# Layer 0 attention: key tiles taken in pairs, and 1024-column exponentials with two banks for sums in the last query tile

## What was changed

The units stay the same; their order, one instruction's width and one bank change.

- **Order on TensorE.** A group's key tiles are cut in pairs (`chunks`; the last one is single where t + 1 is odd). For each pair it issues: the first score of the next pair (of the next group, or tile, at the end), a maximum's scores, the second score, then the values of the pair's two units one behind the other. The turn of the sums stands right behind the first pair's values. The turn of the maxima stands at the end of the second pair of group 6 (of the first, where there is only one).
- **Tile 7.** One exponential of 1024 columns takes a pair (two banks to two places of `pt`), and the sums of odd groups go to bank 2 instead of 6, so that values wait for the copy two groups before.
- **`pt`** is used in turn of four by a running unit number in all tiles; the loops over groups 1 to 4 are written out on TensorE and ScalarE. VectorE keeps its program.

```
+        def score_bank(n, t):
+            return TB[n % 4 if t >= LATE else n % 2]
+        def acc_bank(t, hg):
+            return 2 if t == LATE and hg % 2 else ACCB
+        def chunks(t):
+            return [tuple(range(k, min(k + 2, t + 1))) for k in range(0, t + 1, 2)]
...
             def t_scores(t, hg, kt):
...
+                if t == LATE and hg == 0 and kt in (2, 3):
                     pe.wait_ge(m_free, H0 * ST + MCREDIT)
+                elif n >= 2:
+                    pe.wait_ge(exp_done, n + 1 - (2 if t < LATE or (hg == 0 and kt < 2) else 4))
...
             def values(t, hg, kt):
...
-                    pe.wait_ge(acc_copied, hg + HG0 * t)
+                    pe.wait_ge(acc_copied, HG0 * t + hg - (1 if t == LATE and hg else 0))
...
+                for i, members in enumerate(own):
+                    if i + 1 < len(own):
+                        ahead = [(t, hg, k) for k in own[i + 1]]
+                    elif following(t, hg):
+                        ahead = [(*following(t, hg), k) for k in chunks(following(t, hg)[0])[0]]
+                    else:
+                        ahead = []
+                    share = (4 * i // len(own), -(-4 * (i + 1) // len(own)))
+                    for u in ahead[:1]:
+                        t_scores(*u)
+                    some_maxima(share[0] + 1)
+                    for u in ahead[1:]:
+                        t_scores(*u)
+                    some_maxima(share[1] - 1)
+                    for k in members:
+                        values(t, hg, k)
+                    if i == 0 and (t or hg):
+                        turn(t, hg)
+                    if i + 1 == len(own):
+                        some_maxima(4)
+                    if turns_maxima(t, hg) and i == min(1, len(own) - 1):
+                        m_turn(t + 1)
...
+            def exponentials(t, hg, members):
+                n = unit(t, hg, members[0])
+                if t < LATE or n % 2 or len(members) < 2:
...
+                act.wait_ge(t_filled, n + 2)
+                act.wait_ge(av_done, n + 2 - PT0)
+                b = score_bank(n, t)
+                nc.scalar.activation(pt[:, n % PT0:n % PT0 + 2, :], ps[:, b:b + 2, :], ACT.Exp).then_inc(exp_done, 2)
```

More of the change, by code:

```diff
@@ L514, in t_scores, with values @@
                 last.then_inc(t_filled, 1)
-            def values(t, hg, kt, odd):
-                if kt == 0 and not (t == 0 and isinstance(hg, int) and hg == 0):
-                    pe.wait_ge(acc_copied, hg + HG0 * t)
-                pe.wait_ge(exp_done, unit(t, hg, kt + 1))
+            def values(t, hg, kt):
+                n = unit(t, hg, kt)
+                if kt == 0 and n:
+                    pe.wait_ge(acc_copied, HG0 * t + hg - (1 if t == LATE and hg else 0))
+                pe.wait_ge(exp_done, n + 1)
@@ L521, in values @@
                 for j in range(4):
[L522 to L523 removed]
+                    last = pe.matmul(ps[32 * j:32 * j + 32, acc_bank(t, hg), 0:P], vaug[:, kt, :],
+                                     pt[:, n % PT0, j * P:(j + 1) * P], start=kt == 0, stop=kt == t)
                 last.then_inc(av_done, 1)
[L526 to L557 removed]
@@ new lines, in unit_group, with some_maxima @@
+            def unit_group(t, hg):
+                beside = maxima_beside(t, hg)
+                own = chunks(t)
+                maxima = [lambda j=j: m_scores(beside[0], beside[1] * 4 + j, j) for j in range(4)] if beside else []
+                def some_maxima(upto):
+                    while maxima and 4 - len(maxima) < upto:
+                        maxima.pop(0)()
+                for i, members in enumerate(own):
[20 more added lines that the diff above has]
+                        m_turn(t + 1)
@@ L584, in _ @@
                         stacked(pe, n)
-                groups(pe, t, unit_group)
+                for hg in range(HG0):
+                    unit_group(t, hg)
             turn(ST, 0)
@@ L726, in unit_group @@
+            def unit_group(t, hg):
+                own = chunks(t)
+                for members in own[1:]:
+                    exponentials(t, hg, members)
+                after = (*following(t, hg), chunks(following(t, hg)[0])[0]) if following(t, hg) else None
+                if after:
+                    exponentials(*after[:2], after[2][:1] if t < LATE else after[2])
                 act.wait_ge(av_done, unit(t, hg, t + 1))
-                if not (t == 0 and isinstance(hg, int) and hg == 0):
+                if t or hg:
@@ L728, in unit_group @@
                     act.wait_ge(acc_turned, hg + HG0 * t)
-                nc.scalar.activation(acc_sb[:], ps[:, ACCB, 0:P], ACT.Copy).then_inc(acc_copied, 1)
-                if following:
-                    for k in range(before, lead(nt)):
-                        exponential(nt, nhg, k, nodd)
-            exponential(0, 0, 0, 0)
+                nc.scalar.activation(acc_sb[:], ps[:, acc_bank(t, hg), 0:P], ACT.Copy).then_inc(acc_copied, 1)
+                if after and t < LATE and after[2][1:]:
+                    exponentials(*after[:2], after[2][1:])
@@ L735, in _ @@
+            exponentials(0, 0, (0,))
             for t in range(ST):
-                groups(act, t, unit_group)
+                for hg in range(HG0):
+                    unit_group(t, hg)
                 if t == 1:
```

84 lines of the change are left out of this document (15 added, 69 removed).

## The computation

```
xn = layernorm(x)
q = (xn @ Wq).reshape(b, s, 32, 16)
kv = xn @ Wkv
k, v = kv[..., :16], kv[..., 16:]
scores = einsum('bqhd,bkd->bhqk', q, k) * 16 ** -0.5
scores = where(causal, scores + slopes * (pos_k - pos_q), -inf)
attn = softmax(scores, axis=-1)
out = einsum('bhqk,bkd->bqhd', attn, v).reshape(b, s, 512) @ Wo
x = x + out + ffn0(xn)
```

## Baseline

| | us |
|---|---|
| median of 3 runs | 1791.99 |
| lowest and highest | 1790.95, 1795.12 |
| the profiled execution | 1796.58 |
| its span, first to last instruction | 1794.7 |
| layer 0 attention's units in it (first score to last copy) | 72.0 to 400.8 |

### One profiled run, no edit

The page is one execution under the profiler, slowest core; times in us unless marked ns, Lnnn a source line. Parts: engine busy times, 40 slices in busy tenths (PEclk is TensorE's granted clock), DMA queues, the critical chain, the costliest instruction groups (busy, mean ns, idle before and its releaser), DMA issues. The chain is left out here.

```text
span 1794.7 us, 32844 instructions
## 1 busy us (share of the span) xinstructions
PE 1676.4 (93%) x10959; PEld 1268.4 (71%) x10959; DVE 1119.1 (62%) x1951; ACT 717.3 (40%) x1514; POOL 812.6 (45%) x806
## 2 busy tenths in 40 slices
PE   6769999999789989999989999999999999989999
PEld 4424443338568878878878878878878878867887
DVE  6868877404676666676576576576676676644333
ACT  4425555671145235325325325325415415432221
POOL 4089999100463453354354255255255264234331
PEclk9879999999899999999999999999999999989999
DMA  6540000000210010001001001001001001011101
GB/s 127 61 58 3 2 2 2 2 6 8 69 30 19 13 31 18 13 19 30 7 19 36 1 18 41 0 18 38 2 18 36 7 18 53 1 48 58 49 14 47
DMA packets 36394, 46.70 MB, mean 26 GB/s; under 512 B 12117, under 2 KB 18485, under 8 KB 36261
## 3 DMA queue, kind: packets, MB, share of 16 engines
q1 hardware_dynamic: 36282, 45.11, 10.5%
HBM read 37.56 MB, written 2.10 MB: 22 GB/s over the span
## 5 line engine op out<-in xcount | busy, mean ns | idle before, releaser
L1555 DVE TENSOR_TENSOR ptnl<-ps,ptnh 128x512 fp32r<-128x512 f32 (+1 forms) x320 | 203.6, 637 | 141.3 <-ACT ptnh L1473 135.8
L1473 ACT ACTIVATE ptnh<-ps 128x512 fp32r<-128x512 f32 (+1 forms) x320 | 177.4, 555 | 274.0 <-PE ps L1399 270.8
L71 PE MATMUL ps<-xth,wh 128*128 128x512 f32 (+1 forms) x560 | 225.6, 403 | 5.7 <-POOL wl L2016 4.1
L716 ACT ACTIVATE pt<-ps 128x512 f32<-128x512 f32 x288 | 171.8, 597 | 138.9 <-PE ps L510 81.7
L73 PE MATMUL ps<-xth,wl 128*128 128x512 f32 (+1 forms) x560 | 222.8, 398 | 0.0
L72 PE MATMUL ps<-xtl,wh 128*128 128x512 f32 (+1 forms) x560 | 222.7, 398 | 0.0
L901 DVE TENSOR_REDUCE negm<-ps 128x1 f32<-128x256 f32 (+12 forms) x224 | 178.6, 819 | 55.6 <-PE ps L477 50.6
L1543 DVE TENSOR_REDUCE negm<-ps 128x1 f32<-128x768 f32 (+3 forms) x224 | 183.3, 818 | 35.5 <-PE ps L1377 32.8
L71 PE MATMUL ps<-ptnh,vh 128*128 128x256 f32 x576 | 184.9, 321 | 10.9 <-DVE ptnl L1555 10.4
L73 PE MATMUL ps<-ptnh,vl 128*128 128x256 f32 x576 | 162.1, 281 | 0.0
L72 PE MATMUL ps<-ptnl,vh 128*128 128x256 f32 x576 | 161.6, 280 | 0.0
(11 more groups left out here) (226 smaller groups left out, 3803.2 us busy)
## 6 DMA issues: line engine op xcount, KB each, us to landing
raw<-in_w SPq DMA_DIRECT2D x48, 256.0 KB, 2.6
raw<-in_wo SPq DMA_DIRECT2D x32, 256.0 KB, 2.6
qstack<-qpart SPq DMA_DIRECT2D x40, 128.0 KB, 7.1
raw<-in_gate_main SPq DMA_DIRECT2D x10, 256.0 KB, 2.7
raw<-in_up_main SPq DMA_DIRECT2D x10, 256.0 KB, 2.8
raw<-in_down_main SPq DMA_DIRECT2D x10, 256.0 KB, 2.6
resid<-in_x SPq DMA_DIRECT2D x4, 512.0 KB, 5.1
out<-resid SPq DMA_DIRECT2D x8, 256.0 KB, 2.0
```

What stands on the lines that cost most here:

```text
L71: pe.matmul(out, lh, rh, start=first, stop=False)
L716: nc.scalar.activation(pt[:, at, :], ps[:, TB[at], :], ACT.Exp).then_inc(exp_done, 1)
L1473: nc.scalar.activation(ptnh[:, i % PT_RING, 0:w], ps[:, b, 0:w], ACT.Copy).then_inc(high_ready, 1)
L1555: nc.vector.tensor_tensor(ptnl[:, i % PT_RING, 0:w], ps[:, b, 0:w], ptnh[:, i % PT_RING, 0:w].bitcast(F32), ALU.subtract).then_inc(low_rea ...
```

## On the chip

New time over old: 0.9939, so faster.

| | us |
|---|---|
| kernel before, median of 8 runs on the same chip | 1795.41 (1790.95 to 1798.46) |
| changed kernel, median of 8 runs | 1784.93 (1776.51 to 1789.51) |
| ratio, 95% interval | 0.9939 (0.9922 to 0.9956) |
| span of the profiled execution, before and after | 1794.7 and 1784.4 |
| layer 0 attention in it, before and after | 328.8 and 326.5 |

A forecast was written before the change was run, and what follows sets the result against it. The order of work on TensorE was taken to bound attention. Pairs -28.2, tile 7 waits -2.8, waits inside groups +10.0, tile changes +10.7 and clock +4.7 gave -5.6 us, so 1786.4 us; range 1771 to 1797.

The forecast's parts named there:

- TensorE's order bounds the stage; entering and leaving 32-column products costs time: Layer 0 attention: each entry and exit costs .22 us on TensorE; pairs join 128 of 288 units, 28.2 us less.
- The sum's three parts: TensorE in attention: pairs -28.2 us, clock +4.7, and waits and tile changes -2.8 + 10.0 + 10.7.
- The waits that go in tile 7: Tile 7: .35 us of waiting a group, much for the copy of sums, goes with the second bank; 2.8 us less.
- The waits that come inside groups: Tiles 1 and 3 to 7: TensorE with pairs arrives earlier than its partners and waits; 10.0 us more.
- The turn's wait in tile 5: Tile 5: the turn of the sums waits for VectorE to normalise the group before, .35 us a group.
- The change of a tile: Next tile's first score waits for qstack with less work between: 0.9, 3.1, 3.5, 3.2 and 0 us, 10.7 more.
- The clock: After new idle stretches at tile changes TensorE may run at 0.50: 4.7 us more, bounds 0 and 9.5.
- my three signs of being wrong: Joined unit much above .22 us; tile 5 still 6.2 us a group; TensorE at 0.50 over 20 us after tile 1.
- rival 2: Tile changes: three long half-clock stretches cost 20.4 us instead of 4.7; +10.1, 1802 us; chance 0.09.
- Rival 1: Attention: partners keep up and the clock stays; -20.3, 1771.7 us; chance 0.24, cases between it and the forecast included.
- rival 3: Attention: new waits in every pair, 20 us instead of 10.0; +4.4, 1796.4 us; chance 0.07.

The follow-up runs named there:

- second pair of profiles: Kernel before and changed kernel, each unchanged, run and profiled a second time: 1797.60 us (ratio 1.0004) and 1785.08 us (ratio 0.9935).
- the eight variants of the changed kernel: Changed kernel with edits to pairs, exponential width in tile 7, bank of sums, turn of sums or next tile's first scores, alone or combined: 1779.55 to 1813.78 us.

## Review

### Why the prediction was right, and where it was wrong

**TensorE's order bounds the stage; entering and leaving 32-column products costs time: right.** 0.20 us each on the mean of the stage and 0.245 in tile 7, 0.22 predicted. Shown by the two kernels that differ in the pairs alone.

The sum's three parts can be read from TensorE's busy time, with what it works in the stretches at 0.50 counted at half:

| TensorE in attention, us | before | changed | difference | predicted | second pair of profiles |
|---|---|---|---|---|---|
| work, as if all at 1.00 | 295.7 | 268.5 | -27.2 | -28.2 | -26.0 |
| added by work at 0.50 | 9.0 | 18.2 | +9.2 | +4.7 | +2.4 |
| idle | 24.1 | 39.8 | +15.7 | -2.8 + 10.0 + 10.7 | +15.5 |

In the written-out old order the work is 294.6 us, so about 1 of the 27.2 is the loops'. The two larger parts are right; the clock's was too low in one profile and too high in the other.

**The waits that go in tile 7: right in size, wrong in cause.** The 0.35 us a group exist and went, but the second bank is not what removes them in the new order. Up to 0.16 of them were the loops, which the change writes out and which I costed at nothing, and the rest the wait for the copy: with one unit of values per score the second bank would take it off (6.04 to 5.80, argued from the 0.24 us that it waits), with pairs the second score does, and 0.08 is left for the bank. I had put two parts of the change down as one term and given it to the one that I could name. That there was loop time could be read from the trace: the copies at 376.93, 383.12 and 389.16 are 6.19 and 6.04 us apart.

**The waits that come inside groups: right in kind.** Distance of the middle groups in us; the second column is the kernel before with its loops written out, which the change also has:

| tile | before | written out | predicted | after |
|---|---|---|---|---|
| 1 | 2.80 | 2.71 | 2.70 | 2.81 |
| 2 | 3.50 | 3.48 | 3.28 | 3.44 |
| 3 | 4.52 | 4.41 | 4.28 | 4.34 |
| 4 | 5.33 | 5.26 | 5.15 | 5.14 |
| 5 | 6.15 | 6.15 | 5.84 | 5.87 |
| 6 | 7.16 | 7.12 | 6.70 | 6.61 |
| 7 | 6.12 | 6.04 | 5.01 | 5.03 |

Summed over eight groups, 21.0 us less was predicted and about 19.7 measured (in tile 3 some groups are shorter, mean 4.23). Some 3 of the 19.7 are the loops, at which the prediction had nothing: against the written-out order the pairs make groups of tile 1 longer by 0.10 and those of tile 2 hardly shorter. The turn's wait in tile 5 is 0.36 for 0.35. Tiles 1 and 2 gain 0.1 to 0.2 less than I said and tile 6 0.1 more; no run tells what the missing part waits for.

**The change of a tile: the term was right, its places were not.** The waits for qstack, the maxima and the normalisation are up by 12.5 us (10.7 predicted). At the change from tile 1 to 2 the score waits 5.95 us (5.6 predicted; 4.46 in the second profile):

```profile
140.37 0.59 PE L506 MATMUL ps<-qstack,kstack 124*128 124x512 bf16 x1 [5.95 <-DMA qstack<-mrows]
```

At the next two I predicted 3.5 and 3.2 before the score and it is 1.09 and 0 in both profiles. In their place stands a wait one step earlier, at a maximum (tile 3 to 4):

```profile
207.86 0.27 PE L493 MATMUL ps<-identf,negm 128*32 128x128 f32 x1
...
209.04 0.28 DVE L923 TENSOR_TENSOR mrows<-biasb,mrows 32x128 bf16<-32x128 f32 x1
209.25 2.67 DVE L904 TENSOR_REDUCE negm<-ps 128x1 f32<-128x768 f32 x3
...
210.24 0.50 PE L470 MATMUL ps<-kstack,qstack 121*128 121x512 bf16 x2 [1.90 <-DVE negm L904]
```

VectorE's four steps on the turned maxima stand in front of its next reduction, and the bank that this reduction reads is the one that the next maximum's scores need. I had followed the chain from the turn to qstack and not asked what stands behind those four steps on VectorE. The same wait, 1.81 us, stands at the change from tile 4 to 5, where I had said 0 (253.52; 0.47 in the second profile). From tile 0 to 1 I had said 0.9 because the stall's end was given by other loads; it was 12.47 us for 8.57, since a maximum and values that had been issued before the wait now stand behind it. The run with the later first scores shows that the length of this stall, too, came from the score's place, though filling it gained only 0.8 us there.

**The clock: inside its bounds.** Behind tile 0 the changed kernel has these stretches at 0.50, and this profile of the kernel before has none:

```profile
135.70:145.90 10.20, 5.53 (x30) 2.48 (x31) 5.49 (x10) 1.99 (x5) 9.68 (x6) 0.50 0.02 5
173.20:180.10 6.90, 6.00 (x37) 2.61 (x41) 3.42 (x6) 2.37 (x5) 6.53 (x5) 0.51 0.01 1
210.80:214.20 3.40, 3.40 (x25) 1.53 (x23) 1.15 (x3) 1.19 (x2) 3.21 (x3) 0.50 0.04 7
255.20:258.60 3.40, 3.40 (x24) 1.38 (x23) 1.35 (x2) 0.83 (x2) 3.21 (x3) 0.50 0.02 5
```

TensorE is busy for 18.3 us in them, which costs 9.2 against full speed; in the second profile the three that there are have 12.3 us of work, 6.1. I had 4.7, with 9.5 as the bound. Of my three signs of being wrong one came close: TensorE working at 0.50 for over 20 us. And one premise of mine was the luck of one profile, that 2.51 us of idle time leave no mark. In the second profile of the kernel before (and likewise in the third, behind 2.42 us, and in the written-out one, behind 2.17) the same stall has 3.4 us at 0.50 behind it:

```profile
136.33 0.38 PE L510 MATMUL ps<-qstack,kstack 124*128 124x512 bf16 x1 [2.58 <-DMA qstack<-mrows]
...
137.60:141.00 3.40, 3.40 (x22) 1.05 (x23) 2.42 (x6) 2.75 (x6) 3.21 (x3) 0.50 0.01 2
```

That is 1.7 us which the kernel before often pays itself, so in the second pair the change adds 4.4 behind tile 0. Even shorter stalls than the 5.95 us at 134 have one behind them: 1.90 us before 210.24, at 1.2 GHz from 210.8 on. So rival 2 was the right thing to fear and had too high a price. Rival 1 fails by the clock and by the waits in groups, rival 3 by the pitches.

**What the sum did not have.** It was made for attention, and there the two pairs of profiles give -2.3 and -8.2 us around the predicted -5.6. The rest of the measured 10.5 to 12.3 lies behind attention, where no instruction changed. Three profiles of the kernel before have 1393.9, 1395.5 and 1394.3 us there, the changed kernel 1385.9 and 1389.1, the written-out old order 1392.4, and the eight variants of the changed kernel between 1387.5 and 1392.0. The rows of the windows table say what these 8.0 us are: behind attention the same 7456 instructions keep TensorE busy for 1327.20 us before and 1321.45 after, 5.75 less, and it is idle for 66.7 and 64.4 us, 2.3 less. The first part is the clock: TensorE works 40.2 us at 0.50 there before and 28.7 after, and half of the difference is 5.75. From 600 us to 1560, in layer 1's attention, the kernel before has six such stretches, 3.4 us each and TensorE busy in them; the changed kernel has one, but it has two ahead of 600 us where the other has none. One of the six and the one:

```profile
650.40:653.80 3.40, 3.40 (x10) 2.39 (x9) 1.44 (x4) 0.50 (x2) 2.21 (x2) 0.50 0.00 0
```

```profile
1193.80:1197.20 3.40, 3.40 (x12) 2.40 (x12) 0.65 (x3) 0.69 (x4) 1.67 (x2) 0.50 0.00 0
```

Four of the six stand at one kind of place, and the other two some 10 us behind it. TensorE waits twice for ScalarE there (kernel before):

```profile
648.06 0.39 PE L71 MATMUL ps<-k0h,qth 128*128 128x256 f32 x1 [1.04 <-ACT plong L1500]
...
649.57 0.39 PE L71 MATMUL ps<-k0h,qth 128*128 128x256 f32 x1 [0.81 <-ACT plong L1500]
```

This pair of stalls comes seven times behind 600 us, every 137 us or so, in both kernels and with the same lengths (1.03 to 1.05 and 0.80 to 0.83). Behind it the clock falls in some executions and in others not: in the three profiles of the kernel before 14 times of 21, in the written-out old order once of 7, in the ten profiles of the changed kernel and its variants 22 times of 70. So most of this part of the gain has a place: the same stalls, answered by the clock more or less often. Why more often in the kernel before stays open. No instruction there differs, only the times at which they come. Against pure chance speak the three near values, the third of which came out in the narrow range; the changed kernel's two, though, are 3.2 us apart. The count is not the whole story: the written-out order works only 32.1 us at 0.50 but is idle for 69.2 where the changed kernel is for 64.4, and needs 1392.4. So roughly half of the gain is the forecast one, with some 3 us of loops in it, and the other half has a place but no cause that these runs show. That the whole kernel's time came out nearly twice as much shorter as forecast and still inside the range is in this part luck. The range, 1771 to 1797, was wide enough for it because of the clock's and the waits' bounds, not because such a part had been thought of.

### What to carry to other kernels

Where TensorE alternates between 32-column products and 128-column ones, put the products of the same kind side by side; each joined run took 0.20 us off TensorE's busy time here on the mean, and the page of the profile counts the gap as idle time ended by "issue". The group gets shorter by it only where TensorE alone sets its time (tile 7: all of it; tiles 1 and 4: none). Then follow what waits behind every stall at a stage's joint: moving a waiting score behind the work that didn't need it filled 4.6 us of one stall and gained 0.8 there, and more at the next two joints, while a wait that was taken out of the middle of the groups was given back at the joint. And measure parts alone where a term can be explained twice: with the second score in place, the second bank had only 0.08 us of the same wait left to take.

### What the runs showed of the hardware that was not expected

- A loop on TensorE and ScalarE cost up to 0.16 us a group of some 6 us (6.20 and 6.04), with the same instructions in it; the whole kernel with the loops written out has 0.9982 (0.9968 to 0.9996) of the time.
- Stalls of 1.04 and 0.81 us close to each other were followed by 3.4 us at 1.2 GHz in 14 of 21 places of the kernel before and in 22 of 70 of the changed kernel and its variants, with equal instructions around them. Behind attention TensorE's work at 1.2 GHz was between 23.8 and 40.2 us in the 14 profiles, half of which is time lost, and single runs of the kernel before lie between 1787 and 1809 us.
- A stall of 1.90 us was followed by 3.4 us at 1.2 GHz in the changed kernel (from 210.8 us on; in its second profile one of 2.29 us, from 208.6 on). The stall of the kernel before at 136 us was followed by 2.4 GHz in one profile (2.51 us) and by 3.4 us at 1.2 GHz in the two others (2.58 and 2.42 us). Length of the stall alone doesn't tell them apart, nor does the place in the program.
